# One order of stages for the tower, one lead for the routes: the experts of the old batch before three attentions of the new one

## The diff under test

The tower finishes the old batch (gates, both directions, output, experts) before it starts the three attentions of the new one. Before, the attentions 0 and 1 stood between the directions and between output and experts. With the attentions later, the dense heads of a batch are due later: `DENSE_AT` goes from unit 8 to 13 (11 instead of 6 in batch 7), and 78 dense steps instead of 48 are left for a batch's own units (70 instead of 38 in batch 7, 78 instead of 60 and 52 in batches 1 and 2). Routes for batch b + 1 are three in batch b and one in batch b - 1; it was one and three. The number of routes, dense steps and tower steps over the whole kernel stays as it is.

```diff
--- before.py
+++ after.py
@@ -62,13 +62,14 @@
 HEAD_STEPS = CHUNKS + 4
 DENSE_STEPS = DENSE_PREP + DENSE * HEAD_STEPS
 PREP_FIRST, PREP_UNITS = 4, 2
-DENSE_AT = [None] + [8] * (B - 2) + [6]
-DENSE_REST = [None, 60, 52] + [48] * (B - 4) + [38]
+DENSE_AT = [None] + [13] * (B - 2) + [11]
+DENSE_REST = [None] + [78] * (B - 2) + [70]
 ROUTE_LOAD, CHUNK_LOAD = 1.65, 2.7
 
 
 ROUTE_STEPS = 24
 NORM_STEPS = 3
+AHEAD = 1
 ROUTES_PREP = NORM_STEPS + ROUTE_STEPS // 2
 ROUTES_FREE = NORM_STEPS + 4
 WEIGH_AT = [0.0, 0.15, 0.3, 0.45]
@@ -392,15 +393,10 @@
             def tower(b):
 
                 yield from attend(b - 1, TPB - 1, (ao_h, b * TPB - 1))
-                yield from gates(b - 1)
-                yield from direction(b - 1, 0, b * TPB)
-                yield from attend(b, 0, (y_in, 2 * b - 1))
-                yield from direction(b - 1, 1, b * TPB + 1)
-                yield from mix_out(b - 1)
-                yield from attend(b, 1, (m_done, b))
-                yield from experts(b - 1)
+                yield from mamba_experts(b - 1)
                 load_wg(b)
-                yield from attend(b, 2, (y2_read, b * TPB))
+                for i in range(TPB - 1):
+                    yield from attend(b, i, (ao_h, b * TPB + i) if i > 0 else (y2_read, b * TPB))
 
             def first_tower():
 
@@ -475,9 +471,10 @@
 
             def routing(b):
 
-                yield from route(b + 1, TPB - 1)
+                for j in range(AHEAD, TPB):
+                    yield from route(b + 1, j)
                 yield from route_norm(b + 2)
-                for j in range(TPB - 1):
+                for j in range(AHEAD):
                     yield from route(b + 2, j)
 
 
@@ -501,11 +498,11 @@
             n_first = 2 * NORM_STEPS + (2 * TPB - 1) * ROUTE_STEPS
 
 
-            n_routes = (TPB - 1) * ROUTE_STEPS + NORM_STEPS
+            n_routes = AHEAD * ROUTE_STEPS + NORM_STEPS
             at = 20
             batch(0, (first_tower(), paced(weights, UNITS0)),
                   (first_routes, evenly(n_first, at) + [0] * (UNITS0 - at)),
-                  (many(route_norm(2), *(route_tile(t) for t in range(2 * TPB, 3 * TPB - 1))),
+                  (many(route_norm(2), *(route_tile(t) for t in range(2 * TPB, 2 * TPB + AHEAD))),
                    [0] * at + evenly(ROUTES_PREP, PREP_FIRST) + evenly(n_routes - ROUTES_PREP, UNITS0 - at - PREP_FIRST)),
                   (dense(1, 0, DENSE_STEPS - DENSE_REST[1]),
                    [0] * at + evenly(DENSE_PREP, PREP_FIRST)
@@ -514,14 +511,14 @@
 
             turn = lambda i: (ATTEND_STEPS, 22 + 6 * i, 0.3 + 0.05 * i, 0.9 + 0.5 * i)
             halves = lambda more: [(SOFTPLUS_STEPS, 20, 1.8, 0.4), (NST + 2, 29, 2.4 + more, 1.8)]
-            weights = [turn(3), (GATES_STEPS, 28, 1.2, 0.9), *halves(0.5), turn(0), *halves(0.0),
-                       (OUT_STEPS, 20, 0.2, 1.1), turn(1), (EXPERTS_STEPS, 30, 1.1, 2.2), turn(2)]
+            weights = [turn(3), (GATES_STEPS, 28, 1.2, 0.9), *halves(0.5), *halves(0.0),
+                       (OUT_STEPS, 20, 0.2, 1.1), (EXPERTS_STEPS, 30, 1.1, 2.2), turn(0), turn(1), turn(2)]
             tower_dve, tower_pe = (loads(weights, UNITS, k) for k in (2, 3))
 
             def route_fill(b):
 
                 at, to = DENSE_AT[b], DENSE_AT[b] + PREP_UNITS
-                return (fill(ROUTE_STEPS + ROUTES_FREE, tower_dve[:at], ROUTE_LOAD) + [1] * PREP_UNITS
+                return (fill((TPB - AHEAD) * ROUTE_STEPS + ROUTES_FREE, tower_dve[:at], ROUTE_LOAD) + [1] * PREP_UNITS
                         + fill(n_routes - ROUTES_FREE - PREP_UNITS, tower_dve[to:], ROUTE_LOAD))
 
             def dense_lines(b):
@@ -538,7 +535,8 @@
 
             b = B - 2
             batch(b, (tower(b), paced(weights, UNITS)),
-                  (route(B - 1, TPB - 1), evenly(ROUTE_STEPS, DENSE_AT[b]) + [0] * (UNITS - DENSE_AT[b])),
+                  (many(*(route(B - 1, j) for j in range(AHEAD, TPB))),
+                   fill((TPB - AHEAD) * ROUTE_STEPS, tower_dve[:DENSE_AT[b]], ROUTE_LOAD) + [0] * (UNITS - DENSE_AT[b])),
                   *dense_lines(b))
             store(b - 1)
 
```

## The computation

```python
h = _L0_tok_ref(x, ...)                    # Fourier features, small MLP, layer norm
h = h + _L0_attn_ref(_layernorm(h))        # attention of all 4096 tokens with all
h = h + _L0_ffn_ref(_layernorm(h), ...)    # product keys: 8 heads, the 16 best of 4096 rows, then causal attention
h = h + _L1_attn_ref(_layernorm(h), ...)   # Mamba in two directions
h = h + _L1_ffn_ref(_layernorm(h), ...)    # 8 experts, the 2 best
...
# _L0_ffn_ref, per token and head:
scores, idx = jax.lax.top_k(sim, 16)                       # for both halves of the key
final_scores, pk_idx = jax.lax.top_k(score, 16)            # of the 256 sums
k = einsum('bnhk,bnhkd->bnhd', softmax(final_scores), keys_table[ind])
v = einsum('bnhk,bnhkd->bnhd', softmax(final_scores), values_table[ind])
sim = where(causal, einsum('bihd,bjhd->bhij', q, k), neg)  # causal, within a batch of 512
...
# _L1_attn_ref, per direction, 16 states, 512 steps:
h = h * exp(dt_t * A) + (dt_t * u_t) * B_t ;  y = h . C_t
```

## Where the time went without the edit

| | |
|---|---|
| time, median of 3 | 4602.48 us (4599.84 to 4604.23) |
| profiled execution's own time, its span | 4601.36 us, 4599.6 us |
| PE busy | 3833.3 us (83%) |
| DVE busy | 3050.8 us (66%) |
| POOL busy | 2869.1 us (62%) |
| ACT busy | 2536.4 us (55%) |
| mean granted PE clock | 0.890 of full |
| chain that ended last | PE 57%, DVE 24%, ACT 8% of the span |

### One profiled run, no edit

How to read it: one execution, slowest core, us unless ns; L and a number is a source line. 1 busy time by engine, 2 the same in 40 slices (tenths; PEclk the granted TensorE clock), 3 DMA queues, 4 the chain that set the end, 5 groups by cost and what they waited for, 6 DMA issues and landing times.

```text
span 4599.6 us, 62454 instructions
## 1 busy us (share of the span) xinstructions
PE 3833.3 (83%) x17165; PEld 2247.8 (49%) x17165; DVE 3050.8 (66%) x10688; ACT 2536.4 (55%) x6593; POOL 2869.1 (62%) x2774
## 2 busy tenths in 40 slices
PE   4698888999889888899789879997899789976656
PEld 3344445455445544554556445554455355544423
DVE  5476575445788678787787678767884872175265
ACT  1354444566556665666466746665667557764421
POOL 1177666465667766766676667767667657677600
PEclk9898898998889998999799979998899889988766
DMA  1021111122222221222122212222222213221100
GB/s 26 13 52 48 45 48 42 46 64 56 53 53 71 64 57 47 71 63 60 43 64 68 61 41 66 70 60 52 54 70 66 54 45 77 67 51 49 52 0 1
DMA packets 286871, 240.45 MB, mean 52 GB/s; under 512 B 237282, under 2 KB 237954, under 8 KB 286531
## 3 DMA queue, kind: packets, MB, share of 16 engines
q0 software_dynamic: 88064, 180.53, 15.3%
q1 hardware_dynamic: 190018, 46.55, 4.5%
q10 hardware_dynamic: 8448, 9.44, 0.7%
HBM read 235.25 MB, written 1.05 MB: 51 GB/s over the span
## 4 chain that ended last, share of the span: by engine, by line
PE 57%; DVE 24%; ACT 8%; DVEq 4%; issue 4%; POOL 2%; ACTq 0%; DMA 0%; POOLq 0%
PE bank L876 8%; PE bank L782 7%; PE bank L866 7%; PE bank L744 4%; PE bank L732 4%; DVE mwork L1836 4%; ACT rows L1161 3%; PE bank L919 3%; PE bank L845 2%; PE bank L1009 2%; DVE mwork L1842 2%; PE bank L868 2%; PE bank L858 2%; PE bank L932 2%; DVE weight L1719 2%
## 5 line engine op out<-in xcount | busy, mean ns | idle before, releaser
L672 POOL DMA_INDIRECT rows<-in_kv_table,ids_now x2752 | 2848.9, 1035 | 1411.1 <-issue 874.2
L1161 ACT ACTIVATE rows<-rows,w_ring 128x128 f32<-128x128 f32 x2752 | 871.1, 399 | 42.9 <-DMA rows<-in_kv_table,ids_now 40.5
L876 PE MATMUL bank<-weight,tab 128*128 128x512 f32 x1344 | 703.0, 605 | 6.9 <-ACT weight L1219 6.8
L866 PE MATMUL bank<-part,pick 128*128 128x512 bf16 x2016 | 562.7, 389 | 49.0 <-ACT weight L1219 46.8
L1219 ACT ACTIVATE weight<-bank 128x512 f32<-128x512 f32 x672 | 400.3, 596 | 310.4 <-PE bank L868 307.7
L782 PEld LDWEIGHTS bank<-rows,idf 128*128 128x128 f32 x3264 | 439.8, 214 | 81.3 <-issue 51.8
L782 PE MATMUL bank<-rows,idf 128*128 128x128 f32 x3264 | 449.1, 299 | 24.3 <-DVE rows L1542 20.6
L1213 ACT ACTIVATE away<-bank,away_from 128x512 bf16<-128x512 f32 x672 | 461.3, 686 | 0.6 <-PE bank L858 0.6
L866 PEld LDWEIGHTS bank<-part,pick 128*128 128x128 bf16 x2016 | 192.3, 104 | 335.1 <-ACT weight L1219 126.8
L1836 DVE TENSOR_TENSOR_SCAN mwork<-mwork 128x512 f32<-128x512 f32 x256 | 313.9, 1226 | 25.5 <-issue 2.7
L876 PEld LDWEIGHTS bank<-weight,tab 128*128 128x128 f32 x1344 | 260.4, 195 | 108.8 <-ACT weight L1219 8.9
(11 more groups left out here) (307 smaller groups left out, 6357.2 us busy)
## 6 DMA issues: line engine op xcount, KB each, us to landing
rows<-in_kv_table,ids_now POOLq DMA_INDIRECT x2752
tab<-in_kv_table SPq DMA_DIRECT2D x672, 64.0 KB
mwork<-in_W_gT ACTq DMA_DIRECT2D x8, 1024.0 KB, 5.4
out<-h ACTq DMA_DIRECT2D x8, 128.0 KB, 2.2
xzg<-in_ids_by_feature SPq DMA_DIRECT2D x1, 512.0 KB, 3.6
eW<-in_L_ffn_W SPq DMA_DIRECT2D x2, 256.0 KB
wqpk<-in_L_ffn_Wq_pk SPq DMA_DIRECT2D x2, 128.0 KB
wq<-in_L_ffn_Wq SPq DMA_DIRECT2D x2, 128.0 KB
```

The source lines that it names most:

```text
L672: pool.indirect_dma_start(rows[:, slot, k, :], None, A["kv_table"], bass.IndirectOffsetOnAxis(ap=ids_now[:, parity, c:c + 1], axis=0),).th ...
L866: mm(bank[2][:, :], pick[:, CHUNK * c:CHUNK * c + CHUNK], part[:, h, i, :], start=(i == 0), stop=False)
L876: mm(bank[3][:, :], tab[:, g % TABS, c % PER_TAB, :], weight[:, c % 2, :], start=(c == 0), stop=(c == CHUNKS - 1)).then_inc(acc_ps, 1)
L1161: last = ac(rows[:, slot, k, :], rows[:, slot, k, :], ACT.Copy, scale=w_ring[:, t % RING, c:c + 1])
```

## Expected

PE was taken to bound batch 0's end and stretches without routes, DVE and PE together where directions meet routes. 4602 - 45 - 25 + 30 + 10 = 4572, with a little more gain 4565 us; range 4490 to 4640.

## Measured

New time over old: 1.0115, so slower.

| | before | after |
|---|---|---|
| time, median of 4 runs each | 4602.41 us | 4656.1 us (4649.53 to 4660.31) |
| ratio to before, 95% interval | | 1.0115 (1.0101 to 1.013) |
| span of the profiled execution | 4599.6 us | 4647.7 us |
| mean granted PE clock | 0.890 | 0.896 |

A forecast was written before the change was run, and what follows sets the result against it.

The forecast's parts named there:

- Batch 0 loses 18 dense steps and two routes: Batch 0: about 43 us of PE for the dense steps plus a few us for the routes' matmuls; taken as 45 less.
- Batch 7 gains 32 dense steps: Batch 7: 77 us more PE work, but beside the second direction, where PE idles; taken as +30 us.
- Batches 1 and 2 lose dense steps: Batches 1 and 2: 12 dense steps fewer, 29 us, of which 25 us was taken as gain.
- Batch 6 gets two more routes: Batch 6: two more routes on a DVE with only 44 of 200 us in its second half; +10 us.
- Inside batches 1 to 6: DVE work crowds into the first 13 of 20 units, the last 7 are relieved; zero, within 8 us a batch.
- The strongest way to the other side: First 13 units: DVE becomes the limit, six batches take some 18 us more each, about 4680 us; slower by over 0.2%: 0.22.
- Its sign in the clock: First 13 units: if DVE is the limit, PE starves and its clock stays near 0.82.
- A little more gain is likely: Where attentions run beside a free DVE: a little more gain, from the sum of 4572 to 4565 us.
- The rival that the order itself costs: Order-alone run: batches 3 to 5 take 495 us or more, time 4640 us or more; no chance given.

## Looking back

### Why the prediction was wrong

The forecast was 4565 us (4490 to 4640), faster; measured were 4656.1 us, slower by 1.15%.

A batch after the first is worked in 20 units. The change puts three routes (the search for a tile's 16 best rows, nearly all DVE work) beside the two Mamba directions and the experts, in the first 13 units, and one in the last 5; the dense heads (three heads computed in chunks of table rows, without a gather) are due at unit 13 instead of 8. Before, one route ran in the first 8 units and three at the end.

The main cause: the third route in those first 13 units. With nothing changed in the kernel after but that route moved to the end of the batch before (two routes and two instead of three and one) it takes 4509.63 us, 146.5 us less, and is 2.1% faster than the kernel before. With the change's order and deadline but the old lead of the routes (one and three) it takes 4540.32 us; with the order alone 4602.62 us. So the change holds a gain of 62 us (the later deadline of the dense heads) and a loss of 116 us (the routes' lead); the sum is the +54 measured. Of the 91 us between forecast and result 87 lie in batches 1 to 6: they were to be 15 us shorter and were 72 us longer.

Point by point:

- **Batch 0 loses 18 dense steps and two routes, about 45 us, nearly all of it the dense steps' cost on PE (43 us).** The sum is right, 41.1 us less, the parts are not, so this hit is in part luck. With the dense steps moved and the routes left in place batch 0 became 25.7 us shorter; the two routes gave another 14.1 us, where I had given them a few. The 18 steps hold 14 chunks in the trace, at 2.66 us of PE a chunk 37 us and not 43. Nearly all that the routes gave came with the first of the two (991.5, 978.8 and 977.4 us with three, two and one); why is open.
- **Batch 7 gains 32 dense steps for 30 us instead of 77.** Right in kind and too high: +18.0 us in the change, +15.0 us by the later deadline alone. The steps filled PE's waits: its idle time in the batch fell from 110 to 76 us, and the mean clock rose from 0.83 to 0.86.
- **Batches 1 and 2 lose dense steps, 25 us.** The later deadline alone made them 17.2 us shorter together (16.6 and 0.6). In the change the routes moved in swallowed it: +2.0 and +23.5 us.
- **Batch 6 gets two more routes on a DVE that has only 44 of 200 us in its second half: +10 us.** This term was put too low because it looks at the wrong half. The change puts these routes into the first 13 units, where DVE was busy 201.5 of 280.0 us before they came. There they made the units 38.5 us longer and the batch 44.7 us; only the later deadline's gain of 30.7 us brought the batch to +20.6.
- **Inside batches 1 to 6 the crowded first 13 units and the relieved last 7 "about cancel; I take zero, give or take 8 us a batch".** This is the step that failed. DVE's load there was counted right in kind: 84% busy in the first 13 units of batch 3, 49% in the last 5. What was missing was its price. At 84% DVE had 53 us of idle time in 327 us and looked as if it had room. Moving one route out took 33 us of DVE work away and made the first 13 units 29 us shorter on the mean of batches 1 to 5 (17 to 43), while it made the last 5 units only 6 us longer, since with two routes DVE was busy only 75% there and PE ran 95% busy. The two ends do not cancel; they differ by 22 us a batch. In batches 3 to 5 the change as a whole cost 7 to 10 us each.
- **The strongest way to the other side, DVE as the limit of the first 13 units, 4680 us.** The runs bear it out in the main: those units grow and shrink with DVE's load, though DVE is busy 84% there and not all the time. It gave batches 1 to 6, with the terms above, 108 - 25 + 10 = 93 us more; 72 were measured. Its sign in the clock did not come: the first 13 units of batch 3 ran at a granted clock of 0.95, not 0.82. I had read 0.82 from a 200 us window of the kernel before, 2200 to 2400 us, and took it for the mark of directions and routes together. That window held most of the stretch 2193 to 2265 us, in which the dense heads are prepared, and that stretch alone runs at 0.62; the parts on either side ran at 0.92 and 0.95.
- **"A little more gain is likely", 7 us off the sum.** It had no row behind it, and no run shows it as a gain of its own.

The rival that the order itself costs (directions and experts in one chain, no attention to fill PE's waits) is refuted: the order alone took 4602.62 us, ratio 1.0002. That the loss runs through DVE's queue, and not a gather or a transfer, is supported by the run that took only DVE work out of the routes, the 12 index searches of the dense heads in each: it took 4628.77 us, 27 us less than the change, and 6.5 us less DVE work in the first 13 units shortened them by 4.3 and 4.6 us in the two batches with equal clocks. That is two thirds, not the whole. DVE's wait for the copied key scores grows with the routes too (4.9 us with two, 14.0 us with three), and how much that, PE's matmuls for a route and the clock add is open.

The Trainium skill, page "PSUM — Partial Sum Buffer", section "Engine vs sequencer instructions", says that VectorE's queue is strict FIFO. The trace agrees: in the first 13 units of batch 3 PE waited 10.5 us, once 4.3 us, for a DVE product of 0.67 us; before that product DVE had run a reciprocal of 3.35 us and eight maxima of a route, 1.11 us. The page "Perfetto Trace Analysis" of the Trainium skill, section "Identifying the Most-Contended Engine", takes occupancy as the mark of the engine to work on and warns that matmul busy time does not show how near PE is to its limit. The trace agrees: in the first 13 units of batch 3 PE and DVE were busy 274.12 and 274.01 us in the same 327 us, so busy time alone does not tell them apart. What did was taking work out: the run with less DVE work and the same matmuls was faster.

### What to carry to other kernels

Where several engines run fixed orders that wait for each other, the length of a stage can follow an engine that is 84% busy. So balance the busy share between the stages of a period, and price a step by what moving it changes in the stage's length (here 29 us for the third route in one stage and 6 us in the other), not by whether the average has room. Look for that room in the stage into which the work goes. A change that bundles several moves should be split before it is judged: here one constant turned +1.2% into -2.1%. And cut windows at the stages' own borders before reading a clock or a share from them.

### What the runs showed of the hardware

The same work takes several per cent more or less from batch to batch, and the granted clock differs with it. In the kernel with two routes in the first 13 units of a batch and two at its end, these units of batches 3 and 4 hold the same instructions and DVE work. The columns are the window, its length, the busy us and instructions of PE, PE weight load, DVE, ACT and POOL, the clock, the DMA share and GB/s:

```profile
1923.00:2217.00 294.00, 261.99 (x1095) 139.33 (x1115) 240.70 (x741) 201.30 (x495) 220.72 (x208) 0.97 0.25 63
2394.00:2701.00 307.00, 274.89 (x1097) 145.57 (x1116) 241.27 (x741) 201.70 (x496) 228.04 (x212) 0.92 0.24 61
```

294 us at a mean clock of 0.97 and 307 us at 0.92: 13 us, as much as a batch of the change lost. In the kernel after, batch 2 is the odd one (338.7 us at 0.90 against 326.8 us at 0.95 in batch 3), and it is some 12 us above its neighbours. PE's busy time rises with it (262 to 275 us, and 274 to 290 us); why the clock differs between such batches is open. A batch by itself is a poor witness: batch 3 gives 32 us for the third route and batch 5 gives 17. The comparison of kernels rests on the medians and on means over batches.

The Trainium skill, page "TensorE: Matmul & The Clock Gate", section "What's actually happening", describes a PE clock with two levels, 1.2 and 2.4 GHz, set by how busy PE has been. The trace agrees in kind: in batch 3 of the kernel before, where the dense heads are prepared, PE is busy 64% (46.09 of 72 us) at a mean clock of 0.62 of full, near the lower level, and in the last 5 units of that batch in the kernel after, where it is busy 98% (94.93 of 97 us), it has 1.00.
